# Expert routing with gathers in the first feed-forward of a two-layer attention and mixture-of-experts kernel

**Profiler page.** How to read it: one execution, slowest core, us unless ns; L and a number is a source line. 1 busy time by engine, 2 the same in 40 slices (tenths; PEclk the granted TensorE clock), 3 DMA queues, 4 the chain that set the end, 5 groups by cost and what they waited for, 6 DMA issues and landing times.

```text
span 715.7 us, 12414 instructions
## 1 busy us (share of the span) xinstructions
PE 611.2 (85%) x4030; PEld 487.1 (68%) x4031; DVE 358.0 (50%) x830; ACT 233.2 (33%) x504; POOL 173.5 (24%) x249
## 2 busy tenths in 40 slices
PE   5888999977777687989889898874999999999991
PEld 4588999976666466868768777762565666666660
DVE  4766545533788666558669669545111111111113
ACT  2732223314565323442441442421222222222220
POOL 2100000004444144244264263233001110111010
PEclk9989999997899889999999999985999999999996
DMA  9499100015000000000000000414004444314005
GB/s 330 160 257 234 31 1 1 1 41 253 1 1 1 2 0 1 2 1 1 16 17 1 16 9 8 170 39 168 23 30 183 177 175 183 148 57 176 29 22 184
DMA packets 21167, 56.40 MB, mean 79 GB/s; under 512 B 3104, under 2 KB 16032, under 8 KB 19456
## 3 DMA queue, kind: packets, MB, share of 16 engines
q1 hardware_dynamic: 19440, 51.19, 21.5%
q0 software_dynamic: 1680, 4.60, 1.8%
HBM read 77.49 MB, written 14.07 MB: 128 GB/s over the span
## 4 chain that ended last, share of the span: by engine, by line
PE 59%; DVE 13%; POOL 10%; issue 8%; DMA 4%; ACT 4%; SPq 1%; DVEq 0%; POOLq 0%; ACTq 0%
PE p L373 12%; PE p L735 8%; PE psc L735 7%; PE p L751 7%; POOL R L1562 5%; PE psc L373 4%; DMA WM<-in_w_f_dram 3%; DVE R_halves L1368 2%; PE psc L612 2%; PE p L489 2%; PE p L744 2%; PE p L653 2%; PE p L387 1%; PE p L440 1%; DVE e_sb L1204 1%
## 5 line engine op out<-in xcount | busy, mean ns | idle before, releaser
L1431 DVE TENSOR_TENSOR R<-R,psc 128x448 f32<-128x448 f32 x40 | 24.9, 621 | 124.3 <-PE psc L735 124.3
L373 PE MATMUL p<-WM_halves,xT_halves 128*128 128x352 f32 (+1 forms) x224 | 72.9, 373 | 0.0
L735 PE MATMUL p<-WM,R 128*128 (+1 forms) x160 | 69.0, 554 | 1.8 <-DMA WM<-in_w_f_dram 1.1
L735 PE MATMUL psc<-WM,R 128*128 (+1 forms) x160 | 67.4, 545 | 0.0
L653 PE MATMUL p<-WM_halves,R_halves 128*128 128x256 f32 x384 | 49.9, 287 | 13.4 <-DVE R_halves L1368 13.4
L751 PE MATMUL p<-WM,R 128*128 x266 | 60.5, 379 | 0.0
L751 PEld LDWEIGHTS p<-WM,R 128*128 128x128 f32 x266 | 50.6, 190 | 12.9 <-issue 7.1
L653 PEld LDWEIGHTS p<-WM_halves,R_halves 128*128 128x128 f32 x384 | 47.1, 192 | 16.6 <-issue 16.6
L1562 POOL TENSOR_TENSOR R<-R 128x512 f32<-128x512 f32 x40 | 51.2, 1292 | 24.9 <-DVE R L1307 23.1
L1010 ACT COPY R<-p 128x384 f32<-128x384 f32 (+1 forms) x39 | 20.7, 530 | 108.4 <-PE p L744 108.4
L735 PEld LDWEIGHTS psc<-WM,R 128*128 128x128 f32 x160 | 30.9, 193 | 30.6 <-issue 30.6
(11 more groups left out here) (205 smaller groups left out, 1230.9 us busy)
## 6 DMA issues: line engine op xcount, KB each, us to landing
WM<-in_w_f_dram SPq DMA_DIRECT2D x21, 2688.0 KB, 10.5
slots<-cst SPq DMA_DIRECT2D x64, 128.5 KB, 6.2
WM<-in_w_qkv_dram SPq DMA_DIRECT2D x1, 3072.0 KB, 11.2
WM<-in_w_b_dram SPq DMA_DIRECT2D x1, 2816.0 KB, 11.9
R<-slots SPq DMA_DIRECT2D x21, 128.5 KB, 2.1
ctxs<-in_ctx_a_dram SPq DMA_DIRECT2D x8, 256.0 KB, 4.5
WM<-in_w_o_dram SPq DMA_DIRECT2D x1, 2048.0 KB, 15.6
WQ<-expert_out SPq DMA_DIRECT2D x8, 256.0 KB, 4.8
```

The source lines that it names most:

```text
L373: mm = pe.matmul(out, half(a), half(b), start=(n == 0), stop=(n == len(terms) - 1))
L735: mm = pe.matmul(bank[2 * w + n][:, 0:HF], hsT[:, u, k * P:(k + 1) * P], WM[:, bass.ds(slot + o, HF)], start=(k == 0), stop=(k == KC - 1))
L1431: nc.vector.tensor_tensor(act_f[:, u, n * HF:(n + 1) * HF], silu_f[:, n, :], bank[2 + n][:, 0:HF], ALU.mult).then_inc(f_mul, 1)
```

**Timings so far.**

| | us |
|---|---|
| median of 3 runs | 717.92 (715.66 to 721.05) |
| the profiled execution, its time | 717.77 |
| the profiled execution, its span | 715.7 |
| TensorE busy in the span | 611.2 (85%) |
| VectorE busy | 358.0 (50%) |
| ScalarE busy | 233.2 (33%) |
| GpSimd busy | 173.5 (24%) |
| from the first attention's end to the dense feed-forward's end | about 36 to 161 |
| second attention | about 161 to 257 |

**Computes.**

```python
x = x + sigmoid_attention(layernorm(x), ctx)      # per sequence, no projections
x = x + ffn0(layernorm(x))                        # E=8 experts, hidden 176, top 2 of 8
x = x + attention16(layernorm(x), ctx)            # 16 heads of 16, Wq Wk Wv Wo with biases
x = x + layer(layernorm(x))                       # rope attention (16 heads of 128), then 8 experts of 896, top 2

def ffn0(x):                                      # Wg [8,256], W1 W2 [8,176,256], W3 [8,256,176]
    scores = x @ Wg.T
    w = softmax over the two best scores, placed at their experts
    for e in range(8):
        y += w[:, e] * ((silu(x @ W1[e].T) * (x @ W2[e].T)) @ W3[e].T)
    return y
```

**Modification.** The first feed-forward's rows are sorted by expert on the chip. While the first attention runs, tiles that are through it are normalized on ScalarE, stored to DRAM, transposed and scored (`gate_*`). Ranks within experts come from matmuls with a triangular matrix; every expert's rows are rounded up to whole tiles of 128, in at most 23 tiles, and 23 tiles are always run. A sum of 16 matmuls of one-hot matrices (`gate_ids`) gives the row number for every place. GpSimd gathers each tile's rows from DRAM, TensorE, ScalarE and VectorE run it with the expert's weights addressed by a register, and the result is stored to DRAM. GpSimd then collects each row's two results, and VectorE adds them with their weights (`combine`) at the head of the second attention. Keys and values of the second attention are projected during the routing. In the first attention the two sequences of a tile lie in two halves of the partitions, without zero padding. The initial fill of the later stage's slots in DRAM and the load of its weights move behind the first collects.

```diff
 # TensorE
+                for k in range(KC):                       # a_scores
+                    for b in range(2):
+                        r = slice(S * b, S * b + S)
+                        mm = pe.matmul(bank[2 * q + b][:, k * D:(k + 1) * D], xa[r, q, k * P:(k + 1) * P],
+                                       ctxb[r, t, 0:D], start=True, stop=True)
...
+            c_keys(0); gate_turn(6); c_vals(0); gate_logits(6); gate_ranks(0); c_keys(1); gate_turn(7)
+            c_vals(1); gate_logits(7); c_keys(2); c_vals(2); gate_ranks(1); c_keys(3); c_vals(3); c_keys(4)
+            gate_ids(); c_vals(4)
+            for t in range(5, NT): c_keys(t); c_vals(t)
+            def gate_ids():
+                pe.wait_ge(b_route, PUT)
+                for i in range(2 * NT):
+                    if i == 0 or i == 10:
+                        pe.wait_ge(b_pick, 10 if i == 0 else 16)
+                    mm = pe.matmul(bank[5][:, 0:24], pick[:, i, :], put_b[:, i, :], start=(i == 0), stop=(i == 2 * NT - 1))
+                mm.then_inc(b_rank, 1)
+            def b_turn_x(j):
+                pe.wait_ge(b_in[j % 3], 16 * (j // 3 + 1))
+                if j < 2:
+                    pe.wait_ge(c_vc, NT - 1 + j)
+                after(pe, b_xD, j - 1)
+                for k in range(KC):
+                    mm = pe.transpose(bank[2 + j % 2][:, k * P:(k + 1) * P], xg[:, j % 3, k * P:(k + 1) * P], ident)
+                mm.then_inc(b_x, 1)
+            def b_hidden(j):
...
+                o = pe.value_load(tabb[0:1, 0, j:j + 1], min_val=0, max_val=(E - 1) * W12)
+                pe.wait_ge(b_xD, j + 1)
+                after(pe, b_mul, j - 1)
+                products(bank[j % 2][:, 0:2 * H0],
+                         [(x_halves(j, k), [v[:, bass.ds(o + k * 2 * H0, 2 * H0)] for v in (w12_high, w12_low)])
+                          for k in range(KC)]).then_inc(b_h, 1)
+            def b_turn_act(j):
+                pe.wait_ge(b_mul, j + 1)
+                after(pe, b_tD, j - 1)
+                for i in range(2):
+                    mm = pe.transpose(bank[6 + j % 2][0:HB, i * P:(i + 1) * P], act_b[:, j % 2, i * HB:(i + 1) * HB], ident)
+                mm.then_inc(b_t, 1)
+            def b_down(j):
+                pe.wait_ge(b_tD, j + 1)
...
+                after(pe, b_ys, j - 1)
+                o = pe.value_load(tabb[0:1, 1, j:j + 1], min_val=0, max_val=(E - 1) * W3)
+                products(bank[4 + j % 2][:, 0:D], ...)        # 2 chunks, 3 matmuls each
+            for s in range(TILES_B + 2):                       # TILES_B = 23
+                if s < TILES_B: b_hidden(s)
+                if s >= 2: b_down(s - 2)
+                if 1 <= s <= TILES_B: b_turn_act(s - 1)
+                if s + 2 < TILES_B: b_turn_x(s + 2)
...
 # c_project keeps the queries alone
 # ScalarE
+            for s in range(TILES_B + 2):
+                if s < TILES_B: b_silus(s)                     # Silu of 176 columns
+                if s >= 2: b_result(s - 2)                     # down's 256 columns out of PSUM
+                if 1 <= s <= TILES_B: b_act_high(s - 1)        # 256 columns, high half
+                if s + 2 < TILES_B: b_x_high(s + 2)            # 256 columns, high half
 # VectorE
+            gate_top(5); read_ranks(0); picks(0); gate_top(6); gate_top(7); split_b(0); read_ranks(1)
...                                                            # bases, slots, put_b: eight small operations
+            picks(1)                                           # with picks(0): 16 one-hot matrices, 128x128
...
+            split_b(1)
+            dve.wait_ge(b_rank, IDS_SUMMED)
+            nc.vector.tensor_copy(idb[:, :], bank[5][:, 0:24]).then_inc(b_route, 1)
...
+            for i in range(2, 6): split_b(i)
...
+            for s in range(TILES_B + 2):
+                if s < TILES_B: b_muls(s)
+                if 1 <= s <= TILES_B: b_act_low(s - 1)
+                if s + 2 < TILES_B: b_x_low(s + 2)
+            def combine(t):
+                dve.wait_ge(yk_in[t % 4], 32 * (t // 4 + 1))
+                for k in range(2):
+                    ins = nc.vector.scalar_tensor_tensor(out=tile(X, t), in0=yk_b[:, t % 4, k, :],
+                                                         scalar=pr[:, 2 * t + k:2 * t + k + 1], in1=tile(X, t),
+                                                         op0=ALU.mult, op1=ALU.add)
...
+            combine(0)                                         # then combine(t + 1) ahead of norm_stats(2 * NT + t + 1)
 # GpSimd
+            pool.wait_ge(xn_sent, 16 * NT)
+            pool.wait_ge(b_route, IDS)
+            for j in range(TILES_B):
+                after(pool, b_x, j - 2)
+                nc.gpsimd.indirect_dma_start(xg[:, j % 3, :], None, xn_rows,
+                    bass.IndirectOffsetOnAxis(ap=idb[:, j:j + 1], axis=0)).then_inc(b_in[j % 3], 16)
+            for i in range(3):
+                pool.wait_ge(y_sent[i], 16 * ((TILES_B - 1 - i) // 3 + 1))
+            def collect(t):
+                after(pool, mixed, t - 3)
+                for k in range(2):
+                    nc.gpsimd.indirect_dma_start(yk_b[:, t % 4, k, :], None, y_rows,
+                        bass.IndirectOffsetOnAxis(ap=pos[:, t, k:k + 1], axis=0)).then_inc(yk_in[t % 4], 16)
+            collect(0); collect(1)                             # then collect(t + 2) in each step of the second attention
 # SyncE
+            for j in range(TILES_B):
+                sp.wait_ge(b_ys, j + 1)
+                sp.dma_start(y_rows[j * P:(j + 1) * P, :], y_b[:, j % 3, :]).then_inc(y_sent[j % 3], 16)
+            for t in range(2): sp.wait_ge(yk_in[t], 32)
+            sp.dma_start(wq_low, w_qkv).then_inc(in_wq, 16)
+            sp.dma_start(wo_low, w_o).then_inc(in_wo, 16)
```

More of the change, by code:

```diff
@@ L37 @@
 HID0 = E * H0
-NC0 = HID0 // P
-GW = 2 * H0
-NG0 = HID0 // GW
+HB = H0 // 2
+W12 = KC * 2 * H0
+W3 = 2 * D
+TILES_B = 2 * T // P + E - 1
 NH = 16
@@ L48 @@
 WF = KC * 2 * FF + NCF * D
-WB = KC * 2 * HID0 + NC0 * D
-PIECE_B = WB // 6
+PIECE_12 = 2 * W12
+PIECE_3 = 4 * W3
+GROUPS_A = ((0, 1), (1, 2), (2, 4), (4, 8))
+GROUP_OF = [g for g, (a, b) in enumerate(GROUPS_A) for _ in range(a, b)]
+NORMS = [("a", 0), ("a", 1), ("a", 2)]
+for _s in range(1, NT + 1):
+    NORMS += [("a", _s + 2)] * (_s + 2 < NT) + [("b", _s - 1)]
+NORM_A, NORM_B = ([NORMS.index((k, t)) for t in range(NT)] for k in "ab")
 TILES_F = 2 * T // P + E - 1
@@ L65 @@
 NCONST = _at
+CONST_B = {}
+_at = 0
+for _name, _n in (("iota", P), ("token", NT), ("rows_t", 24)):
+    CONST_B[_name] = (_at, _at + _n)
+    _at += _n
+NCONST_B = _at
 ROWS = ("bv", "bo", "ln_w", "ff_ln_w")
@@ new lines, in build, with cb, scratch @@
+        xa = R1[:, 2048:2560].rearrange("p (q n) -> p q n", q=2)
+        xnb = R2[:, 0:NT * D].rearrange("p (t n) -> p t n", t=NT)
+        def cb(name):
+            a, b = CONST_B[name]
+            return e_sb[:, a:b]
+        def scratch(at_, n):
+            return e_sb[:, NCONST_B + at_:NCONST_B + at_ + n]
+        top_b = scratch(0, NT * 8).rearrange("p (t n) -> p t n", t=NT)
+        topi_b = scratch(64, NT * 8).bitcast(U32).rearrange("p (t n) -> p t n", t=NT)
+        put_b = scratch(128, 2 * NT * 24).rearrange("p (i n) -> p i n", i=2 * NT)
@@ new lines, in build @@
+        per_e = scratch(128, 2 * NT * E).rearrange("p (i e) -> p i e", e=E)
+        place_cmp = scratch(512, 24 * E).rearrange("p (n e) -> p n e", e=E)
+        rank, rank_row, base_of, slot_of, tile_of = (scratch(704 + 16 * i, 16) for i in range(5))
+        rows_e, rows_up, rows_before = (scratch(784 + 8 * i, 8) for i in range(3))
+        rank_i = scratch(816 + 24, 16).bitcast(I32)
+        expert_of = scratch(816, 24)
+        pick = XP[:, :].rearrange("p (i n) -> p i n", i=2 * NT)
+        xg = R2[:, 0:3 * D].rearrange("p (q n) -> p q n", q=3)
@@ L262, in build @@
             sem(n) for n in "f_t f_tc f_h f_silu f_mul f_T f_Tc f_y f_ys f_left f_ids".split())
-        g_in = [sem(f"g_in{t}") for t in range(NT)]
+        g_in = in_x + in_ctx
         g_first, g_sum, g_out = sem("g_first"), sem("g_sum"), sem("g_out")
@@ new lines, in _ @@
+            sp.dma_start(cst[:, :], consts).then_inc(in_cst, 16)
+            sp.dma_start(wg[:, :], wg_b).then_inc(in_cst, 16)
+            sp.dma_start(e_sb[:, 0:NCONST_B], consts_b).then_inc(in_cst, 16)
+            sp.dma_start(bqk[:, :], b_c).then_inc(in_wc, 16)
+            sp.dma_start(R1[:, 0:4 * KC * D], w_c).then_inc(in_wc, 16)
+            for i in range(4):
+                v = slice(i * PIECE_12, (i + 1) * PIECE_12)
+                sp.dma_start(w12_low[:, v], w_b[:, v]).then_inc(in_wb[i], 16)
@@ L313, in _ @@
+            for t in range(2):
+                sp.wait_ge(yk_in[t], 32)
+            sp.dma_start(wq_low, w_qkv).then_inc(in_wq, 16)
+            sp.dma_start(wo_low, w_o).then_inc(in_wo, 16)
+            sp.wait_ge(in_cst, 48)
             fill = cst[:, CONST["fill"][0]:CONST["fill"][1]]
@@ L381, in a_scores @@
                 q = t % 2
```

(267 more changed lines are left out.)

434 lines of the change are left out of this document (192 added, 242 removed).

**Effect.** Faster: a run takes 1.2% less time than it did.

The changed kernel takes 709.21 us (707.52 to 711.48, 4 runs) against 717.43 us of the kernel before, a ratio of 0.988 (95% interval 0.983 to 0.993): faster by 1.2%, about half of what was forecast. The profiled execution took 709.78 us, its span is 708.0 us.

What follows compares the result with a forecast made beforehand. The prediction took TensorE to bound the dense feed-forward and VectorE the second attention; 21 us won ahead of that attention, less 4 to 6 lost in it, gave about 16 to 18 us net, 700 us, between 682 and 724.

Steps and rivals of the forecast that it cites:

- A tile costs TensorE 2.2 us: Routed stage: a 128-row tile's matmuls and transposes take about 2.2 us; chained across engines 2.7 us, 23 tiles in 62 us.
- The routing delays the first product to 64 us: Behind the first attention: some 25 us of small serial VectorE work, keys and values beside it; first hidden product at 64 us.
- Storing, collecting and first mixing take 8 us: Between last routed tile, about 129 us, and second attention: another 8 us, so that attention begins near 137 instead of 158.
- The second attention grows by 6 us: Second attention: VectorE keeps its work and gains two 0.41 us mixing operations a tile; stage grows about 6 us to 105.
- The sum: Whole kernel: 21 us won ahead of the second attention, 4 to 6 lost in it, about 16 to 18 us net.
- A gather's 0.98 us doesn't set the pace: Routed stage: a gather holds GpSimd for 0.98 us, with three in flight, so gathers don't set the pace.
- The strongest way to slower: Routed tiles: exposed four-engine chain and falling TensorE clock give 4.5 us a tile, 104 us for 23, kernel 742 us.
- Everything behind the second attention stays: From 257 us on, behind the second attention: everything stays as before.

**Why the prediction was right in direction and wrong in size.**

Faster was right; the likeliest time, 700 us, and the net gain of 16 to 18 us were not: 709.2 us, 8.2 us gained. The range of 682 to 724 us held the time.

**The main cause of the measured outcome.** The routed stage replaces 116 us of TensorE's work by 62 us, but its 23 tiles last 76 us, and 20 us of that are 46 loads of weight addresses into TensorE's registers. With those loads replaced by constants, a routed tile took 2.20 us instead of 3.12, and the second attention began 20.4 us earlier; with all 46 made in one block ahead of the tiles, the tiles took 2.27 us, each with its own expert, and the block alone 26.8 us, 0.58 us a load. So the loads between the products are what slows the tiles. What is left after them and after 33 us of routing is a stage that begins its successor 6.7 us earlier than the dense one had, and a second attention shorter by 2.3 us (98.0 to 95.6); 1.3 us are lost again behind it.

Point by point:

- *A tile costs TensorE 2.2 us, and the chain down, eviction, transpose, eviction, subtraction raises it to 2.7 us.* This is the step that failed. The 2.2 us was right: it is what the tiles take when TensorE loads no registers (2.20 us). The chain adds nothing even then, though only just: the subtraction that a down product waits for ended 0.05 us before it without the loads, and about 1 us before it with them. The 0.5 us added for the chain was wrong in kind, and the term that was really there, about 0.9 us of register loads per tile, was missing although the diff shows two of them for each tile. In the sum: first product to last store was forecast at 65 us and measured at 75.8.
- *The routing delays the first product to 64 us.* It was 69.2. The sum of the one-hot matrices took 5.2 us, and part of the stretch ran at a lower clock: 0.53 from 36 to 46 us, and 0.80 from 52 to 58. In the profiled execution of a kernel that differs only in later transfers, that stretch had a clock of 1.00, the sum took 4.0 us, the first product came at 65.3 and the first store at 71.1 instead of 76.4 us. So this term varies by 4 to 5 us between executions, with the clock as the difference seen, and at the higher clock the forecast nearly held.
- *Storing, collecting and first mixing take 8 us.* From the last store's issue to the first mixing it was 6.5 us.
- *The second attention grows by 6 us, because VectorE sets its pace and gets two more operations a tile.* This step failed too, in the kernel's favour: the stage shrank by 2.3 us. The step of 9.37 us between two maxima had been read as VectorE's work, and its gaps were put at nothing. In that step VectorE was busy for 8.2 us, and between the first and the last of the eight maxima for 53.1 of 67.5 us; the 14.3 us of gaps ended mostly with TensorE's products and ScalarE's exponentials. With the projections of keys and values put back beside the queries, and the mixing in place, VectorE did 57.3 us of work there in 65.7 us: the 4.2 us of added work went into its gaps. With the projections moved out as well it did the same work in 60.7 us, so their move is worth 5 us of this stage (4 to 6 us of the time). Now, with 3.4 us of gaps left in 60.7, VectorE comes near to setting the pace there. Part of the gain was lost ahead of the first maximum, 15.3 us instead of 10.9, to the wait told below.
- *The sum.* The second attention began 14.5 us later than forecast (5.2 from the routing and 10.8 from the tiles, less 1.5 in storing and collecting) and was 9.4 us shorter than forecast. The second error hid almost two thirds of the first, and that is luck: with a stage of 105 us the kernel would have been about as slow as before (709.2 + 9.4 us).
- *A gather's 0.98 us doesn't set the pace.* Right: 1.02 us each, and GpSimd waits for TensorE.
- *The strongest way to slower: 4.5 us a tile with TensorE's clock falling in the gaps.* It didn't come: 3.12 us a tile at a granted clock of 0.95.
- *Everything behind the second attention stays.* 459.6 us before, 460.9 after.

A wait that the forecast didn't have is the third tile's collect, which lands 9.6 us after its issue behind 5 MB of weight loads, where the first collects take 2.7 us; VectorE stands 6.6 us for it. Moving the weight loads behind three tiles' collects and the fill behind all of them left the time at 708.6 us: the wait went to the next tile's collect (8.3 us). The Trainium skill, "DMA: Bandwidth & Descriptors", section "Queues, rings and completion order", says that each DMA engine takes turns between the queues it has work for, a packet at a time. The landings of 2.7 us alone and 8 to 10 us beside the loads agree with it, and so does the wait moving along with the loads; neither shows that the turns are the reason. How much of the stage such transfers cost in all stays open.

With the loads gone and nothing else changed, 709.2 - 20 = 689 us is an estimate, worked out from the 20.4 us above; no run had it with every row at its own expert.

**What to carry to other kernels.**

When work is made sparse by addresses computed on the chip, price the loads of those addresses into the engine that uses them as its own instructions, in its own order: two of them in a tile with 2.2 us of products added 0.9 us, 20 us over 23 tiles. Moving them into a block doesn't help where nothing runs beside the block. And before calling an engine the pace of a stage from a steady period, add up its busy time and its gaps over all tiles, without the stage's start and end: 14 us of gaps there absorbed 4 us of additions, and the larger gain lay with what the gaps waited for.

**What the runs showed of the hardware.**

A load of a weight address from SBUF into a TensorE register (one `value_load` of the kernel) took 0.58 us when 46 followed each other, 26.8 us in all; two of them left 0.92 us of gaps a tile among queued matmuls. Matmuls addressed by a register already loaded ran at 2.27 us a tile, against 2.20 with constant addresses.

TensorE's granted clock in one and the same stretch of the routing differed between executions: 36 to 46 us, the kernel after and then the one with the bulk transfers moved behind it.

```profile
36.00:46.00 10.00, 10.00 (x42) 9.34 (x43) 6.14 (x33) 4.10 (x14) 1.00 (x3) 0.53 0.20 69
```

```profile
36.00:46.00 10.00, 6.98 (x49) 5.72 (x47) 7.65 (x42) 7.47 (x22) 0.81 (x2) 1.00 0.19 66
```

At 0.53, near the lower level of 1.2 GHz, 42 matmuls filled the 10 us; at 1.00, the 2.4 GHz level, 49 took 7.0. Neither run shows why the same instructions came out at either clock.
